# A mixture-of-experts layer: the second product in whole fp32, and sorted rows turned by the DMA

## What was changed

The second layer of all 27 pairs takes fp32 squares and fp32 `w2` (before: the first four pairs; the others three products of fp32r parts). The split of `w2` into two fp32r parts and that of the hidden values are dropped. The square of a pair is made on VectorE from `z_ps` and the relu (before: on ScalarE), with three buffers. The rows of groups two and three are loaded from DRAM straight into `xt`, transposed by the DMA; the TensorE products with an identity, the ScalarE copies behind them and the identity go. The first remainder of the pieces, `t_rest`, is made on VectorE from PSUM (before: a ScalarE copy and GpSimd). ScalarE's shared relus and squares stand in another order, the gate weights are made after pair 4's square, the load of group three stands behind the write of pair 8 (before: 9), the first group's blocks are combined from pair 15 on (before: 21), and `fin` has a buffer of its own (before: it lay over `w2_in`).

```diff
-F32_PAIRS = 4
-LOAD_AT = {3: 1, 9: 2}
+LOAD_AT = {3: 1, 8: 2}
+COMBINE_AT = 15
...
-        w2_hl = sb("w2_hl", [P, E, 2, KD * D], F32R)
+        fin = sb("fin", [P, J, 2, D])
...
-        squares = sb("squares", [P, 2, 2, H])
-        ht_hl = sb("ht_hl", [P, HRING, 2, 2, KD * P], F32R)
+        squares = sb("squares", [P, HRING, 2, H])
...
             def load_sorted(g):
                 sp.wait_ge(scattered[g], 16 * 2 * len(G_J[g]))
-                sorted_rows = sorted_dram[g].rearrange("(t p) k -> p t k", p=P)
                 for q, (gq, t0, n) in enumerate(XQ):
                     if gq == g:
-                        a, b = t0 - G_T0[g], t0 - NTA
-                        sp.dma_start(xs[:, b:b + n, :], sorted_rows[:, a:a + n, :]).then_inc(xs_loaded[q], 16)
+                        a = t0 - G_T0[g]
+                        sp.dma_start(xt[:, t0 * P:(t0 + n) * P], sorted_dram[g][a * P:(a + n) * P, :], transpose=True)\
+                            .then_inc(xs_loaded[q], 16)
...
-            pool.wait_ge(t_hi_copied, 1)
-            pool.wait_ge(t32_copied, 1)
-            nc.gpsimd.tensor_tensor(t_rest.rearrange("p (j k) -> p j k", k=LANE), t32.rearrange("p (j k) -> p j k", k=LANE),
-                                    t16[:, :, 0, :], ALU.subtract).then_inc(t_rest_ready, 1)
+            pool.wait_ge(t_rest_ready, 1)
...
-            pool.wait_ge(w2_lo, E // 2)
-            pool.wait_ge(y_done, F32_PAIRS)
...
-                    pe.wait_ge(xt_copied, QUAD_OF[2 * n + tiles_of_pair(n) - 1] + 1)
-                    if n - 2 < F32_PAIRS:
-                        pe.wait_ge(relu_done, n - 1)
-                    else:
-                        pe.wait_ge(h_hi, n - 1 - F32_PAIRS)
+                    for q in sorted({QUAD_OF[2 * n], QUAD_OF[2 * n + tiles_of_pair(n) - 1]}):
+                        if q >= NQA:
+                            pe.wait_ge(xs_loaded[q], 16)
+                    pe.wait_ge(h_squared, n - 1)
...
                     for k in range(KD):
-                        y_at = y_ps[:, n % 2, t * D:(t + 1) * D]
-                        if n < F32_PAIRS:
-                            last = mm(y_at, squares[:, n % 2, t, k * P:(k + 1) * P],
-                                      w2_in[:, bass.ds(e, 1), k * D:(k + 1) * D].rearrange("p a d -> p (a d)"),
-                                      start=(k == 0), stop=(k == KD - 1))
-                        else:
-                            for i, (hp, wq) in enumerate(((0, 0), (0, 1), (1, 0))):
-                                last = mm(y_at, ht_hl[:, n % HRING, hp, t, k * P:(k + 1) * P],
-                                          w2_hl[:, bass.ds(e, 1), wq, k * D:(k + 1) * D].rearrange("p a d -> p (a d)"),
-                                          start=(k == 0 and i == 0), stop=(k == KD - 1 and i == 2))
+                        last = mm(y_ps[:, n % 2, t * D:(t + 1) * D], squares[:, n % HRING, t, k * P:(k + 1) * P],
+                                  w2_in[:, bass.ds(e, 1), k * D:(k + 1) * D].rearrange("p a d -> p (a d)"),
+                                  start=(k == 0), stop=(k == KD - 1))
...
-                if n + 3 < NP:
-                    last_tile = 2 * (n + 3) + tiles_of_pair(n + 3) - 1
-                    while next_quad <= QUAD_OF[last_tile]:
-                        transpose_x(next_quad)
-                        next_quad += 1
...
-            def square(n):
-                count = tiles_of_pair(n)
-                act.wait_ge(relu_done, n + 1)
-                if n < 2:
-                    act.wait_ge(vw_lo, 1)
-                elif n - 2 < F32_PAIRS:
-                    act.wait_ge(y_done, n - 1)
-                copy(squares[:, n % 2, 0:count, :], relus[:, n % 2, 0:count, :], ACT.Square).then_inc(h_squared, 1)
...
+            dve.wait_ge(t_hi_copied, 1)
+            dve.wait_ge(t_hi2_copied, 1)
+            tt(t_rest.rearrange("p (j k) -> p j k", k=LANE), rows_ps.rearrange("p (j k) -> p j k", k=LANE), t16[:, :, 0, :],
+               ALU.subtract).then_inc(t_rest_ready, 1)
...
-            for i in range(E // 2):
-                split_w2(i)
...
-            def split_h(n):
+            def square(n):
                 count = tiles_of_pair(n)
                 dve.wait_ge(relu_done, n + 1)
-                if n >= HRING + F32_PAIRS:
+                if n == 0:
+                    dve.wait_ge(vw_lo, 1)
+                if n >= HRING:
                     dve.wait_ge(y_done, n - HRING + 1)
                 at_ = n % 2 * 2
-                stt(ht_hl[:, n % HRING, 0, 0:count, :], z_ps[:, at_:at_ + count, 0:KD * P], 0.0,
-                    relus[:, n % 2, 0:count, :], ALU.max, ALU.mult).then_inc(h_hi, 1)
-                dve.wait_ge(h_hi, n + 1 - F32_PAIRS)
-                dve.wait_ge(h_squared, n + 1)
-                tt(ht_hl[:, n % HRING, 1, 0:count, :], squares[:, n % 2, 0:count, :],
-                   ht_hl[:, n % HRING, 0, 0:count, :].bitcast(F32), ALU.subtract).then_inc(h_lo, 1)
+                stt(squares[:, n % HRING, 0:count, :], z_ps[:, at_:at_ + count, 0:KD * P], 0.0,
+                    relus[:, n % 2, 0:count, :], ALU.max, ALU.mult).then_inc(h_squared, 1)
```

More of the change, by code:

```diff
@@ L6 @@
 F32 = mybir.dt.float32
-F32R = mybir.dt.float32r
 BF16 = mybir.dt.bfloat16
@@ L93, in build_moe @@
         pack16 = sb("pack16", [P, F16_PACK], F16)
-        ident16 = sb("ident16", [P, P], BF16)
         iota = sb("iota", [P, NTA * P], F16)
-        wreg = sb("wdec_region", [P, max(RANK * (D + 1), J * 2 * D)])
+        wreg = sb("wdec_region", [P, max(RANK * (D + 1), E * KD * D)])
         xt_in = sb("x_cols", [P, CT, KD, NC, P])
@@ L143, in build_moe @@
         w2_in = wreg[:, 0:E * KD * D].rearrange("p (e d) -> p e d", e=E)
-        fin = wreg[:, 0:J * 2 * D].rearrange("p (j c d) -> p j c d", c=2, d=D)
-        t32 = relus[:, 0, :, :].rearrange("p t h -> p (t h)")
         t_rest = relus[:, 1, :, :].rearrange("p t h -> p (t h)")
@@ L171, in build_moe @@
         totals_ps = sh_ps[:, 0:CT * E]
-        xt_ps = [route_ps, sh_ps]
         small_loaded = sem("small_loaded")
@@ L207, in build_moe @@
         hot_used = sem("hot_used")
-        xt_done = sem("xt_done")
         z_done = sem("z_done")
@@ L217, in build_moe @@
         t_hi_copied = sem("t_hi_copied")
-        t32_copied = sem("t32_copied")
         t_hi2_copied = sem("t_hi2_copied")
@@ L226, in build_moe @@
         vw_lo = sem("vw_lo")
-        w2_hi = sem("w2_hi")
-        w2_lo = sem("w2_lo")
         h_squared = sem("h_squared")
-        h_hi = sem("h_hi")
-        h_lo = sem("h_lo")
         sh_relu = sem("sh_relu")
@@ L236, in build_moe @@
         y_copied = sem("y_copied")
-        ident_ready = sem("ident_ready")
         vg_ready = sem("vg_ready")
@@ L497, in shared_second @@
                     pe.wait_ge(sh_square, KD * NC)
-                    pe.wait_ge(xt_copied, NXQ)
-                    pe.wait_ge(h_lo, NP - F32_PAIRS)
+                    pe.wait_ge(h_squared, NP)
                 if i >= SHARED_RING:
@@ L515, in _ @@
             pe.wait_ge(small16_loaded, 16)
-            pe.wait_ge(t_hi_copied, 1)
-            pe.wait_ge(t32_copied, 1)
+            pe.wait_ge(t_rest_ready, 1)
             pe.wait_ge(t_hi2_copied, 1)
@@ L541, in _ @@
             pe.wait_ge(t_lo_ready, 1)
-            pe.wait_ge(sh_relu, KD * NC)
             for i in range(2 * NC):
@@ L546, in _ @@
                 for b in range(NQA):
+                    if i == 0:
+                        pe.wait_ge(sh_relu, NC + b + 1)
                     w = XQ[b][2] * P
@@ L563, in owner_of @@
                 return pe.snap(owner_regs[tile % (2 * QUAD)], min_val=0, max_val=E - 1)
[L565 to L574, removed]
             def first_layer(n):
@@ L599, in second_layer @@
             def second_layer(n):
-                if n < F32_PAIRS:
-                    pe.wait_ge(h_squared, n + 1)
-                else:
-                    pe.wait_ge(w2_lo, E // 2)
-                    pe.wait_ge(h_lo, n + 1 - F32_PAIRS)
+                pe.wait_ge(h_squared, n + 1)
                 if n < 2:
@@ L628, in _ @@
             pe.wait_ge(w2_loaded, 16)
-            next_quad = NQA
             for n in range(NP):
@@ L647, in _ @@
             copy = nc.scalar.activation
-            def split_w2(i):
-                copy(w2_hl[:, 2 * i:2 * i + 2, 0, :], w2_in[:, 2 * i:2 * i + 2, :], ACT.Copy).then_inc(w2_hi, 1)
             def shared_relu(m, c):
@@ L659, in shared_square @@
                 copy(part, part, ACT.Square).then_inc(sh_square, 1)
-            def rows_of(i):
-                return rows_ps.rearrange("p (j k) -> p j k", k=LANE)
             act.wait_ge(mu_loaded, 16)
@@ L671, in _ @@
             copy(t16[:, :, 0, :], rows_ps.rearrange("p (j k) -> p j k", k=LANE), ACT.Copy).then_inc(t_hi_copied, 1)
-            copy(t32, rows_ps[:, :], ACT.Copy).then_inc(t32_copied, 1)
             copy(t16[:, :, 3, :], rows_ps.rearrange("p (j k) -> p j k", k=LANE), ACT.Copy).then_inc(t_hi2_copied, 1)
@@ L677, in _ @@
```

(77 more changed lines are left out.)

## What the kernel has to compute

```python
def cond(x, mu, W_dec, b_dec, V):           # x (2, 1024, 256), mu (2, 128), rank K = 30
    U = (mu @ W_dec + b_dec).reshape(B, 257, K)
    param = jnp.einsum('bik,kj->bij', U, V)
    return jnp.einsum('bsd,bde->bse', x, param[:, :-1, :]) + param[:, -1, :][:, None, :]

def ffn(x, gate_w, lb_bias, w1, w2, cfc, cproj):   # 8 experts, 2 for each of 2048 rows
    logits = jnp.einsum('btd,ed->bte', x, gate_w)
    _, idx = jax.lax.top_k(logits + lb_bias, 2)
    w = jax.nn.sigmoid(jnp.take_along_axis(logits, idx, axis=-1))
    w = w / (jnp.sum(w, axis=-1, keepdims=True) + 1e-06)
    ...
    hidden = jnp.square(jax.nn.relu(jnp.einsum('nd,ehd->neh', xf, w1)))
    expert_out = jnp.einsum('neh,edh->ned', hidden, w2)
    moe_out = jnp.einsum('ned,ne->nd', expert_out, we).reshape(Bx, Tx, Dx)
    sh = jnp.square(jax.nn.relu(jnp.einsum('btd,hd->bth', x, cfc)))
    return moe_out + jnp.einsum('bth,dh->btd', sh, cproj)

out = x + ffn(cond(x, cond_512, ...), ...)
```

## Baseline

| | before |
|---|---|
| median of 3 runs, us | 158.48 |
| profiled execution, us | 158.53 |
| its span, us | 156.5 |
| TensorE (PE) busy, us | 120.0 (77%) |
| VectorE (DVE) busy, us | 76.8 (49%) |
| ScalarE (ACT) busy, us | 72.0 (46%) |
| GpSimd (POOL) busy, us | 69.0 (44%) |
| share of PE in the chain that ended last | 53% |
| second layer, split form (L619), share of that chain | 23% |
| second layer, whole fp32 (L614), share of that chain | 6% |

### One profiled run, no edit

One profiled execution on the slowest core, in us unless ns is written; L12 is line 12 of the kernel. 1 busy time (PEld: TensorE's weight loads), 2 busy tenths in 40 slices (PEclk: granted clock), 3 DMA queues, 4 the chain that ended last, 5 costly groups with the idle time before them and its releaser, 6 DMA issues.

```text
span 156.5 us, 2981 instructions
## 1 busy us (share of the span) xinstructions
PE 120.0 (77%) x955; PEld 89.7 (57%) x956; DVE 76.8 (49%) x144; ACT 72.0 (46%) x127; POOL 69.0 (44%) x67
## 2 busy tenths in 40 slices
PE   0788798816878999197979779797987979999900
PEld 0234574502326888086858657685765869988700
DVE  3100229781899016233336343343637555199982
ACT  3000007959248768337656574575656556200000
POOL 8100044157799777760047700000027777727720
PEclk9999956996998699959999999999999999999995
DMA  4999999947993143942145942312115575856773
GB/s 110 382 401 415 406 430 414 445 183 235 286 317 120 31 136 121 244 136 96 59 131 161 275 145 71 121 64 87 67 67 169 172 218 163 235 159 175 210 223 134
DMA packets 21710, 31.36 MB, mean 200 GB/s; under 512 B 7296, under 2 KB 17792, under 8 KB 21184
## 3 DMA queue, kind: packets, MB, share of 16 engines
q1 hardware_dynamic: 19024, 22.84, 42.8%
q0 software_dynamic: 2672, 8.33, 16.9%
HBM read 19.69 MB, written 11.47 MB: 199 GB/s over the span
## 4 chain that ended last, share of the span: by engine, by line
PE 53%; DMA 13%; DVE 9%; ACT 8%; issue 7%; POOL 4%; SPq 3%; POOLq 1%; ACTq 0%
PE y_ps L619 23%; PE z_ps L592 9%; PE z_ps L595 7%; DMA wdec_region<-wdec_dram 6%; PE y_ps L614 6%; ACT xt L702 4%; POOL wdec_region L395 4%; PE z_ps L548 3%; DMA wdec_region<-expert_rows,slot_i 3%; DMA expert_rows<-y_sb 3%; SPq L291 2%; ACT y_sb L730 2%; DMA xs<-t_sorted 2%; PE z_ps L440 2%; DVE y_sb L829 2%
## 5 line engine op out<-in xcount | busy, mean ns | idle before, releaser
L395 POOL DMA_INDIRECT wdec_region<-expert_rows,slot_i x32 | 31.2, 976 | 49.3 <-DMA expert_rows<-y_sb 40.4
L619 PE MATMUL y_ps<-w_hl,ht_hl 128*128 x270 | 38.5, 294 | 0.5
L887 DVE SCALAR_TENSOR_TENSOR ht_hl<-z_ps,relus 128x512 fp32r<-128x512 f32 (+1 forms) x23 | 15.6, 680 | 44.3 <-ACT relus L714 44.3
L619 PEld LDWEIGHTS y_ps<-w_hl,ht_hl 128*128 128x128 f32 x270 | 34.4, 194 | 3.3 <-issue 3.3
L382 POOL DMA_INDIRECT t_sorted<-t_pieces,slot_i x24 | 29.6, 1233 | 11.8 <-issue 7.0
L592 PE MATMUL z_ps<-xt,w_major 128*128 128x128 bf16 x106 | 22.5, 228 | 11.3 <-ACT xt L702 10.8
L714 ACT ACTIVATE relus<-z_ps 128x512 f32<-128x512 f32 (+1 forms) x27 | 15.8, 587 | 16.6 <-PE z_ps L595 16.6
L595 PE MATMUL z_ps<-xt,w_minor 96*128 96x128 bf16 x106 | 21.6, 220 | 0.1
L730 ACT ACTIVATE y_sb<-y_ps 128x512 f32<-128x512 f32 (+1 forms) x27 | 15.8, 586 | 11.0 <-PE y_ps L619 10.9
L592 PEld LDWEIGHTS z_ps<-xt,w_major 128*128 x106 | 10.2, 96 | 18.4 <-issue 13.9
L723 ACT ACTIVATE squares<-relus 128x512 f32<-128x512 f32 (+1 forms) x27 | 16.9, 624 | 3.8 <-PE y_ps L614 3.0
(11 more groups left out here) (100 smaller groups left out, 119.5 us busy)
## 6 DMA issues: line engine op xcount, KB each, us to landing
expert_rows<-y_sb SPq DMA_DIRECT2D x25, 256.0 KB, 2.2
wdec_region<-wdec_dram SPq DMA_DIRECT2D x7, 514.0 KB, 7.1
x_cols<-xT_dram SPq DMA_DIRECT2D x4, 512.0 KB, 11.0
w_sb<-w_dram SPq DMA_DIRECT2D x2, 1024.0 KB, 15.6
wdec_region<-w_dram POOLq DMA_DIRECT2D x1, 2048.0 KB, 12.8
w_sb<-xrows_dram SPq DMA_DIRECT2D x1, 2048.0 KB, 10.8
out_dram<-wdec_region SPq DMA_DIRECT2D x16, 128.0 KB, 2.6
xs<-t_sorted SPq DMA_DIRECT2D x8, 128.0 KB, 3.1
```

The lines of the kernel that those rows point to most:

```text
L395: nc.gpsimd.indirect_dma_start(out=fin[:, j, c, :], out_offset=None, in_=y_dram[g], in_offset=bass.IndirectOffsetOnAxis(ap=slot_i[:, c, j: ...
L619: last = mm(y_at, ht_hl[:, n % HRING, hp, t, k * P:(k + 1) * P], w2_hl[:, bass.ds(e, 1), wq, k * D:(k + 1) * D].rearrange("p a d -> p (a d)"),
```

## Measured

New time over old: 0.8723, so faster.

The kernel after takes 138.91 us (median of 4 runs, 137.55 to 140.36), against 158.38 us for the kernel before in the same comparison (156.92 to 158.53). The ratio is 0.8723, 95% interval 0.8628 to 0.8818: 12 to 14% faster. (It is taken from undisturbed runs alone, and so lies a little under the ratio of the medians.)

A forecast was written before the change was run, and what follows sets the result against it. It took TensorE and a hand-over to it as the bound where the change acts. Sixteen gathers until 122 us, 16.6 us for the last eight and 2 us beyond the span were given as 141.5 us, range 137 to 149.

The forecast's parts named there:

- The pace: Pairs behind the first load: all run at the whole-fp32 pace of 2.25 us, where the split form took 3.36 us each.
- the longer hand-over of the split: Split-form second layer: with the turn, it accounts for two pairs taking 6.72 us although their twelve products take 1.67 us.
- The turn by a DMA: Sorted rows of groups two and three: a transposing load takes the turn off TensorE and ScalarE, allowing 2.25 us a pair.
- The scatters: GpSimd: without the 4.61 us split of w2, the 5.99 us scatter shortens; 16 scatters end near 57 us, land near 60.
- The first load: Transposing load behind the fourth write: issued near 61 us, takes 4 to 5 us, TensorE idles some 3, pair 7 starts near 65.5.
- The end: Pair 18 ends near 97 us, rows written by 101, 16 gathers at 1.3 us until 122, then eight more; span 139.
- The way to a loss: Each transposing load holds the sync queue 9 us or more, pair 18 waits until about 116; time 160 us; slower: chance 0.07.
- its terms (122, 16.6 and 2): End of the 16 gathers at 122 us, last group's eight gathers 16.6 us, time beyond the span 2 us.

## Looking back

### Why the prediction was right in its time, and where a step missed

The forecast was 141.5 us, range 137 to 149; measured were 138.91 us, and 137.11 on another chip. The main cause of the gain is that TensorE no longer waits for the turn of the sorted rows. Before, the product with the identity and the ScalarE copy stood directly ahead of the first layer that needed them, once in two pairs, and nothing covered the copy: 10.8 us of waiting in all, with the first-layer products behind each wait about twice as far apart (0.12 us instead of 0.06). With this turn alone taken away and all else left as before the kernel took 143.68 us, 8.8% less than before, and the stretch from pair 3 to pair 18 fell from 51.8 to 41.4 us. With the rest of the change made and the turn alone kept it took 154.88 us, 2.0% less, with 52.0 us for that stretch. Both together give 14.2% on that chip, 3.4 points more than the sum (each ratio is known to about one point): while the wait was there, the other form of the second layer did not shorten two pairs (6.66 against 6.72 us); once it was gone, two pairs took 4.50 us with whole fp32 and 5.3 with the split form, and the stretch 38.6 to 39.0 us against 41.4.

Point by point:

- **The pace.** The forecast took the 2.25 us of the fp32 pairs for all pairs. Measured: 2.25 us, in every pair from 69.48 to 96.44 us. ScalarE's two copies and VectorE's one square (0.68 us) did fit under it. (The forecast's "eight products" of a pair are four in the program; each leaves two records.)
- **What made the old pace slow.** The forecast named two things: the turn, and "the longer hand-over of the split". The second half failed. With the split form and no turn, TensorE showed no wait for the split values; what it lost (5.3 us for two pairs against 4.50) lay in issue and, in every second pair, in first-layer products 0.12 us apart. Why they stand so is not isolated.
- **The turn by a DMA.** The forecast took the turn off TensorE and ScalarE as the gain; what paid was that nobody waited for it, and most of that is to be had without a transposing load. With the rest of the change made and the turn on TensorE and ScalarE again, directly ahead of its user, the ratio to before was 0.980; with the same work one pair earlier it was 0.899 (141.45 us, two pairs in 4.72 us, 0.22 more than without any turn); with the transposing load it was 0.858. So 8.1 of these 12.2 points came from the place alone.
- **The scatters.** The split of `w2` on VectorE (4.61 us) had one scatter on GpSimd take 5.99 us; in the kernel that kept the split and lost only the turn one took 5.29; in the kernel after the longest takes 1.41. The forecast had 16 scatters end near 57 us (they are the second group's, where it says the first); the last ended at 56.1. By the Trainium skill (SBUF — State Buffer, SBUF: two separate sides) a VectorE operation with two SBUF inputs and a GpSimd one that reads SBUF lock each other out, and the one that starts first keeps the ports for the whole instruction. The trace agrees in so far as the scatter took 5.0 us longer beside 4.61 us of split; but its record had begun 0.2 us ahead of the split, and it was the one that was held. This was on no path: in the kernel that kept the long scatter the sixteenth one ended at 57.7 us and the first load was issued at 60.31 us, in the kernel after at 60.31 us as well, each time behind the write of pair 3. What the shorter scatters are worth with an earlier load no run shows.
- **The first load.** Forecast: 4 to 5 us, TensorE idle for 3. Measured: 3.68 us (median of ten 4.0), idle for 2.64. The term that was missing is what comes behind the wait, 2.6 us: the first layer took 1.2 us instead of 0.47, and the next second layer 3.46 instead of 1.78. The granted clock was 1.00 during the wait and up to 65.7 us, 1.6 us after TensorE had started again, then 0.50 up to 69.1 (1.2 GHz instead of 2.4), then 1.00 again. The Trainium skill (TensorE: Matmul & The Clock Gate, Part 1) has the halved clock as the state of an idle TensorE that activity releases; the trace agrees in that the low stretch came behind the wait and ended under work, though not within the wait itself. With the load one write earlier there was no wait and no such stretch, and pair 3 to pair 18 took 4.8 us less (34.2 against 39.0). That the miss did little to the forecast is luck: pair 7 had been put at 65.5 us, 1.4 too late (measured 64.13), against 2.6 too little behind it, so that pair 18 ended at 98.24 where 97 was forecast.
- **The end.** Forecast: pair 18, then 24 gathers at 1.3 us, past the last pair at 114 us; span 139. Measured: rows written at 101.0 us, gathers from 101.84 at 1.27 us (23 steps in 29.21 us), last pair through at 113.9 us, span 137.8. With half of the second layer left out from pair 19 on the time did not move (137.52 against 137.11 us). So the faster pace counts for the pairs up to pair 18, not for the last eight. In the kernel before, 43.5 us passed from pair 18 to the end, with TensorE in the chain up to the last pair; now it is 39.6.
- **The way to a loss.** It needed 9 us of the sync queue for each transposing load. They took 1.26 us to issue and 2.5 to 4.6 us to land.

The profiled execution took 139.63 us, 1.9 under the point forecast. Of these 1.0 is the end: from the first of the last eight gathers to the end of the span it took 15.6 us (122.16 to 137.8), where before, and in the forecast, it took 16.6. The other 0.9 lies in the forecast's own sum: its terms (122, 16.6 and 2) add up to 140.6, and it gave 141.5.

### What to carry to other kernels

A piece of work that stands directly ahead of its user costs its whole latency on the bound engine, however little work it is: before replacing it by another mechanism, move it one step earlier. With the rest of the change made this brought 8.1 of the 12.2 points that the transposing load brought (ratio 0.980, then 0.899, and 0.858); with the split form it was not tried. When a pace improves, look where the chain leaves the engine that sets it, for from there on the pace buys nothing. And count a wait of TensorE at more than its length: here 2.64 us of waiting cost 4.8 us, by the slower products and the low granted clock behind it.

### What the runs showed that I had not expected

- A whole-fp32 product of 256 columns leaves two records 0.22 us apart, and so takes 0.44 us; the three fp32r products that replace it stand 0.14 us apart. So the four whole ones of a pair (1.78 us) cost TensorE 0.11 us more than the twelve parts (1.67 us), and two pairs were nevertheless 0.8 us shorter with them, since no gap of issue stood ahead of the first layer and its products stood 0.06 us apart in all pairs, where with the parts they stood 0.12 apart in every second one.
- One number in a table, behind which write a load is issued, was worth 4.8 us in the trace (from pair 3 to pair 18, 34.2 us against 39.0; against a second profile of the kernel after, 38.6, it is 4.5), with a wait of TensorE of only 2.64 us to be had.
- Transposing loads and the `expert_rows` writes shared the sync queue with no price on the path: six loads held its issue for 8.54 us (60.31 to 68.85), the writes of `expert_rows` landed in 2.5 us (median of all) where before they took 2.2, and TensorE waited for none of them.
